# First layer of a conditioned sequence model: four chunks written out in place of an engine loop, and the first chunk's maximum in two halves

**Profile.** The page is one execution under the profiler, slowest core; times in us unless marked ns, Lnnn a source line. Parts: engine busy times, 40 slices in busy tenths (PEclk is TensorE's granted clock), DMA queues, the critical chain, the costliest instruction groups (busy, mean ns, idle before and its releaser), DMA issues. The chain is left out here.

```text
span 910.3 us, 22207 instructions
## 1 busy us (share of the span) xinstructions
PE 831.5 (91%) x9131; PEld 628.3 (69%) x9131; DVE 700.4 (77%) x865; ACT 504.0 (55%) x713; POOL 440.7 (48%) x301
## 2 busy tenths in 40 slices
PE   4789999999999977766899999999999998999996
PEld 3566666676676634655787887878878886777774
DVE  6486886967879896698788888888888866566566
ACT  4453454444535515665776686766876467365451
POOL 4362221323322543477677767777678646541100
PEclk9999999999999979999999999999999999999999
DMA  9324233342334315310000000000000000686771
GB/s 297 112 74 141 93 118 118 93 140 93 118 121 134 109 58 170 115 23 14 2 14 13 14 2 14 14 14 13 2 14 15 13 13 3 152 177 160 183 187 70
DMA packets 59788, 73.47 MB, mean 81 GB/s; under 512 B 20720, under 2 KB 45296, under 8 KB 59120
## 3 DMA queue, kind: packets, MB, share of 16 engines
q1 hardware_dynamic: 59696, 72.15, 28.6%
HBM read 46.57 MB, written 21.36 MB: 75 GB/s over the span
## 5 line engine op out<-in xcount | busy, mean ns | idle before, releaser
L425 PE MATMUL bank<-norm_hi,ff_hi 128*128 128x512 f32 x256 | 108.6, 424 | 5.2 <-ACT f_g L1056 3.2
L927 ACT ACTIVATE g<-bank 128x512 f32<-128x512 f32 x64 | 38.3, 598 | 130.1 <-PE bank L427 130.0
L427 PE MATMUL bank<-norm_hi,ff_lo 128*128 128x512 f32 x256 | 100.1, 391 | 0.0
L426 PE MATMUL bank<-norm_lo,ff_hi 128*128 128x512 f32 x256 | 100.1, 391 | 0.0
L812 POOL TENSOR_TENSOR pT_lo<-pr,pT_hi 128x1024 bf16<-128x1024 f32 x32 | 79.7, 2495 | 27.1 <-ACT pT_hi L1039 27.1
L1284 DVE TENSOR_TENSOR h<-bank,g 128x512 f32<-128x512 f32 x64 | 44.1, 689 | 62.2 <-PE bank L427 62.1
L427 PE MATMUL bank<-norm_hi,k_lo 128*128 128x512 f32 (+1 forms) x256 | 87.0, 340 | 0.0
L1533 DVE TENSOR_TENSOR f_lo<-f_h,f_hi 128x512 fp32r<-128x512 f32 x64 | 73.4, 1147 | 13.7 <-ACT f_hi L1063 13.7
L425 PE MATMUL bank<-norm_hi,k_hi 128*128 128x512 f32 x128 | 62.6, 489 | 4.8 <-DVE up_lo L437 2.4
L1528 DVE TENSOR_TENSOR f_h<-bank,f_g 128x512 f32<-128x512 f32 x64 | 43.8, 684 | 29.7 <-PE bank L427 25.0
L1784 PE MATMUL score<-raw_a,hsd 128*128 128x512 f32 x112 | 60.4, 621 | 5.2 <-ACT raw_b L938 5.2
(11 more groups left out here) (254 smaller groups left out, 2559.3 us busy)
## 6 DMA issues: line engine op xcount, KB each, us to landing
raw_a<-in_genW SPq DMA_DIRECT2D x64, 256.0 KB
generated<-raw_b SPq DMA_DIRECT2D x32, 512.0 KB, 3.0
wd<-generated SPq DMA_DIRECT2D x16, 512.0 KB, 5.7
wu<-generated SPq DMA_DIRECT2D x16, 512.0 KB, 6.8
x<-in_xT SPq DMA_DIRECT2D x8, 512.0 KB, 13.1
vB<-vT SPq DMA_DIRECT2D x64, 64.0 KB
out_T<-o SPq DMA_DIRECT2D x16, 256.0 KB, 6.7
raw_a<-in_upT SPq DMA_DIRECT2D x4, 512.0 KB, 8.3
```

The lines of the kernel that those rows point to most:

```text
L425: nc.tensor.matmul(out_, w_hi, hi, start=start, stop=False)
L426: nc.tensor.matmul(out_, w_hi, lo, start=False, stop=False)
L427: return nc.tensor.matmul(out_, w_lo, hi, start=False, stop=stop)
L927: nc.scalar.activation(g[:, m % 2], bank[2 * (m % 2)][:], ACT.Gelu).then_inc(g_ready, 1)
```

**Old kernel.**

- time, median of 3: 909.55 us
- profiled execution: time: 911.78 us
- profiled execution: span: 910.3 us
- mean granted clock of TensorE: 0.983
- PE busy: 831.5 us (91%)
- DVE busy: 700.4 us (77%)
- ACT busy: 504.0 us (55%)
- POOL busy: 440.7 us (48%)
- PE busy, 96 to 135 us, in the loop: 37.82 of 39.00 us
- PE busy, 235 to 280 us, chunk 6 for the most part: 45.00 of 45.00 us
- first layer's chunks: about 30 to 350 us

**Reference program.**

```python
scale = cond @ norm_w.T + 1.0
ms = jnp.mean(x * x, axis=-1, keepdims=True)
h = x * (scale[:, None, :] * jax.lax.rsqrt(ms + EPS))
u = h @ up_w.T
val, gate = jnp.split(u, 2, axis=-1)
h = val * jax.nn.gelu(gate, approximate=False)
hq = act_quant(h)      # scale = 127 / max|h| of the token; round(h * scale) / scale
wq = weight_quant(down_w)  # scale = 1 / mean|w|; clip(round(w * scale), -1, 1) / scale
y = hq @ wq.T
return y + x
```

**Patch.**

`schedule` has chunks 2 to 5 in a loop of the building program, with constants for chunk and parity, in place of a loop of the engines. The maximum of chunk 0 is taken in two halves, as that of chunk 7 already is: the first four tiles after step 3 of chunk 0, the last four, with a pass that combines the two, at the start of chunk 1. The second and third pass of the weight rounding move from the end of chunk 0 into steps 2 and 3 of chunk 1, and their buffer from half of `h` into the place of `q`.

```diff
--- before.py
+++ after.py
@@ -561,20 +561,17 @@
                 y_ready = sem("l0_y")
                 ysc_ready = sem("l0_ysc")
                 y_done = sem("l0_y_done")
-                wround = h[:, 1, 0:4].rearrange("p m t -> p (m t)")
+                wround = place("wround", [P, 2048], F32, Q_AT)[:]
                 gin_ready = [sem("gin_ready0"), sem("gin_ready1")]
                 gen_psum = sem("gen_psum")
                 gen_act = sem("gen_act")
 
-                def schedule(engine_iter, fori):
+                def schedule(engine_iter):
 
                     engine_iter(0, 0, "cnr")
                     engine_iter(1, 1, "cpnrg")
-                    with fori(1, 3, 1) as i:
-                        for par in range(2):
-                            engine_iter(i * 2 + par, par, "cpynrg")
-                    engine_iter(6, 0, "cpynrg")
-                    engine_iter(7, 1, "cpynrg")
+                    for c in range(2, CHUNKS):
+                        engine_iter(c, c % 2, "cpynrg")
 
                 def early(c, n):
                     return isinstance(c, int) and c < n
@@ -908,7 +905,7 @@
 
                             pass
 
-                        schedule(it0, pool.Fori)
+                        schedule(it0)
                         n, k = norm_of(CHUNKS + 1)
                         pool.wait_ge(val_ready, CHUNKS * 8)
                         split_qkvo(None, pool, raw_a[:], qkvo_hi[:], k0_lo[:], wh_ready, wl_ready)
@@ -985,7 +982,7 @@
                                     n, k = norm_of(c + 2)
                                     n.act_read(act, k)
                                     n.act_root(act, k)
-                        schedule(it0, act.Fori)
+                        schedule(it0)
 
                         def q_part(u):
 
@@ -1367,20 +1364,22 @@
                                 nc.vector.tensor_scalar(diag[:, j, i], ident[:], tok[:, 2 - j, i:i + 1], wscale[:, 3:4] if j else 127.0,
                                                         ALU.mult, ALU.mult).then_inc(diag_ready, 1)
 
-                        def maximum_part():
-
-                            dve.wait_ge(h_ready, CHUNKS * 8 - 4)
-                            dve.wait_ge(r_psum, CHUNKS * 2 - 2)
-                            nc.vector.tensor_reduce(mx_part[:], h[:, 1, 0:4].rearrange("p m t -> p t m"), AX.X, ALU.max,
+                        def maximum_part(c, par):
+
+                            dve.wait_ge(h_ready, c * 8 + 4)
+                            if c > 0:
+                                dve.wait_ge(r_psum, c * 2)
+                            nc.vector.tensor_reduce(mx_part[:], h[:, par, 0:4].rearrange("p m t -> p t m"), AX.X, ALU.max,
                                                     apply_absolute_value=True).then_inc(part_ready, 1)
 
-                        def maximum_rest():
-
-                            dve.wait_ge(h_ready, CHUNKS * 8)
-                            dve.wait_ge(mxT_ready, CHUNKS - 1)
-                            nc.vector.tensor_reduce(mx[:], h[:, 1, 4:8].rearrange("p m t -> p t m"), AX.X, ALU.max,
+                        def maximum_rest(c, par):
+
+                            dve.wait_ge(h_ready, c * 8 + 8)
+                            if c > 0:
+                                dve.wait_ge(mxT_ready, c)
+                            nc.vector.tensor_reduce(mx[:], h[:, par, 4:8].rearrange("p m t -> p t m"), AX.X, ALU.max,
                                                     apply_absolute_value=True).then_inc(part_ready, 1)
-                            dve.wait_ge(part_ready, 2)
+                            dve.wait_ge(part_ready, 4 if c > 0 else 2)
                             nc.vector.tensor_tensor(mx[:], mx[:], mx_part[:], ALU.max).then_inc(mx_ready, 1)
 
                         def quantize(c, par, i):
@@ -1405,18 +1404,18 @@
                                 nc.vector.tensor_tensor(xs, xs, ys[:, t], ALU.add).then_inc(y_done, 1)
 
                         def it0(c, par, what):
-                            if "p" in what:
+                            if "p" in what and "y" not in what and early(c, 2):
+                                maximum_rest(0, 0)
+                            elif "p" in what:
                                 token_max(c - 1, 1 - par)
                             for m in range(MT):
                                 if early(c, 1) and m >= 6:
                                     quantize_weights(m - 6)
-                                if "p" in what and "y" not in what and early(c, 2) and m == 0:
-                                    dve.wait_ge(wq, 6)
                                 if "c" in what:
                                     if m == 0 and "y" in what:
                                         dve.wait_ge(q_ready, c * 4 - 4)
                                     if m == 4 and isinstance(c, int) and c == CHUNKS - 1:
-                                        maximum_part()
+                                        maximum_part(CHUNKS - 1, 1)
                                     gated(c, par, m)
                                 if early(c, 1) and m < 4:
                                     split_weights(None, dve, raw_a[:], up_hi, up_lo, by_tile[4 + m:5 + m], uph_ready, upl_ready, 4 + m)
@@ -1424,9 +1423,8 @@
                                     base_terms(dve, 2)
                                 if early(c, 1) and m == 5:
                                     take_vectors(dve)
-                                if early(c, 1) and m == 7:
-                                    quantize_weights(2)
-                                    quantize_weights(3)
+                                if early(c, 1) and m == 3:
+                                    maximum_part(0, 0)
                                 if "p" in what and "y" not in what and early(c, 2) and m < 2:
                                     shift_vectors(dve, m)
                                 if m == 0 and "y" in what:
@@ -1437,6 +1435,8 @@
                                     scale_pieces(c - 1)
                                 if m == 2 and "p" in what:
                                     place_rows(c - 1)
+                                if "p" in what and "y" not in what and early(c, 2) and m in (2, 3):
+                                    quantize_weights(m)
                                 if m == 2 and "n" in what:
                                     n, k = norm_of(c + 1)
                                     n.dve_scale(dve, k)
@@ -1447,7 +1447,7 @@
                                 if m == 4 and "n" in what:
                                     n, k = norm_of(c + 1)
                                     n.dve_lo(dve, k, 1 - par)
-                        schedule(it0, dve.Fori)
+                        schedule(it0)
 
                         def q_part(u):
 
@@ -1731,7 +1731,7 @@
                             finish_last(CHUNKS - 2)
                             finish_last(CHUNKS - 1)
                         last, (n, k) = CHUNKS - 1, norm_of(CHUNKS + 1)
-                        maximum_rest()
+                        maximum_rest(CHUNKS - 1, 1)
                         token_scales(last, bank[0][:])
                         diagonal(last, 0)
                         q_part(0)
@@ -1845,7 +1845,7 @@
                                 pe.wait_ge(rs_ready, c * 2)
                                 for k in range(4):
                                     down(c, k)
-                        schedule(it0, pe.Fori)
+                        schedule(it0)
 
                         def normed(v):
 
```

**Predicted.** In the first layer TensorE was taken to set the pace, 98% or more busy in nearly every chunk, losing time at chunk starts. 909.55 - 5.5 (maximum) - 5.2 (loop) = 898.9; predicted 899 us, range 896 to 903.

**After the run.** Change in run time: -0.5%.

The changed kernel took 904.61 us, the median of 9 runs (901.82 to 907.04), beside 909.08 us of the kernel before (median of 9, 907.78 to 910.99): a ratio of 0.995, 95% interval 0.9935 to 0.9965. That is faster by 4.5 us. The forecast was 899 us in a range of 896 to 903, a gain of 10.6 us: the right side, and more than twice too much.

A forecast was written before the change was run, and what follows sets the result against it.

The forecast's parts named there:

- writing the loop out: Starts of chunks 2 to 5: table load moves behind the root into idle time, ending TensorE's waits for the copy; 5.2 us.
- the term for chunk 0's maximum: End of chunk 0: splitting the maximum removes TensorE's 3.8 us wait and most of the slow stretch, 1.7 us; 5.5 us.
- 1.7 us of low clock: After TensorE's wait for chunk 0's maximum: generating products and neighbours run slowly at a lower clock; 1.7 us counted as gained.
- The moved rounding passes: 2.7 us move into VectorE's gaps in chunk 1, 1.5 and 3.6 us long; they delay the next chunk's scaling by 1.2 us.
- should reach the end: Whole kernel: nearly all of the summed gain, 5.5 and 5.2 us, lies on TensorE, so it should shorten the final time.

The follow-up runs named there:

- the second comparison: The unchanged whole change timed again against the kernel before: 902.81 us (6 runs), ratio 0.9926; gain 5.8 us by the medians, 6.7 us by the ratio.
- a variant of the changed kernel: The whole change with GpSimd's constants of the attention made after its normalization work of chunk 1: 901.32 us (4 runs), ratio 0.9909 to the kernel before.
- third profile: The kernel before, unchanged, profiled a third time: measured 911.08 us, span 909.6 us.
- second profile after: Profile from the repeat of the unchanged whole change: span 901.1 us; that repeat's median was 902.81 us.

**Why the prediction was right in its direction and wrong in its size.**

**The main cause of the gain is the place of ScalarE's GELU table load.** In the engine loop each of chunks 2 to 5 waited for its gate tile and only then loaded the table, 1.28 us, and TensorE then stood still 1.2 us for the copy behind it: 4.9 us in the four chunks. The forecast took 5.2 us for writing the loop out. The four chunks went from 149.39 to 144.26 us, 5.1 us less, and with the loop written out alone they took 144.16 us and the kernel 905.10 us beside 908.62. With the loop kept and only the table loaded early, by a one-element GELU behind the root, the four chunks took 144.35 us and the kernel 904.53 us beside 909.89. So it is the load's place, and not the branches of the loop, that cost the time; this term was right in mechanism and in size.

The Trainium skill, "ScalarE: Activation LUTs", section "What ACT_TABLE_LOAD costs", gives about 1283 ns for one load, the same for every set; the 1.28 us of every load in these traces agrees. In the same sentence the Trainium skill adds about 1380 ns of drain to every switch. These traces don't show that: in the loop before the load ran from 136.21 to 137.49 us and the GELU started at 137.50. The number of loads in these chunks is the same before and after, and only what they stand behind changed.

**Two steps failed. The first is the term for chunk 0's maximum, 5.5 us, of which 3.5 came.** The forecast took the whole wait of 3.8 us and 1.7 us of low clock as gained. Both went: before, the stretch from 64 to 68 us had a granted clock of 0.79, and after it 1.00. From the trace's stretches of time (us, busy us and instructions of each engine, granted clock, DMA share, GB/s), first before, then after:

```profile
64.00:68.00 4.00, 1.71 (x5) 1.24 (x6) 4.00 (x4) 0.00 (x0) 3.84 (x4) 0.79 0.00 0
```

```profile
64.00:68.00 4.00, 2.15 (x9) 1.07 (x8) 3.93 (x7) 0.14 (x1) 1.82 (x2) 1.00 0.70 217
```

A clock of 0.79 on average is a mixture of the two levels, 2.4 GHz and 1.2 GHz; TensorE had stood idle for 3.8 us just before it went on at 66.29 us. But TensorE is no busier after, 2.15 of 4 us, for it waits again. Chunk 1 fell from 37.00 to 33.46 us, by 3.5 us and not 5.5, because of the new wait of 1.85 us: 3.8 + 1.7 - 1.85 = 3.65 is what these rows add up to, and 3.54 was measured. The timeline after shows where it comes from:

```profile
41.46 3.88 DVE L1372 TENSOR_REDUCE mx_part<-h 128x512 f32<-128x2048 f32 x1
...
53.85 3.88 DVE L1380 TENSOR_REDUCE mx<-h 128x512 f32<-128x2048 f32 x1
57.76 0.69 DVE L1383 TENSOR_TENSOR mx<-mx,mx_part 128x512 f32<-128x512 f32 x1
...
60.54 1.27 POOL L291 TENSOR_TENSOR norm_nt<-norm_mse,norm_y 128x512 f32<-128x512 f32 x1
60.77 1.26 DVE L1316 TENSOR_SCALAR cv<-cv,vec 128x64 f32<-128x64 f32 x2
61.89 2.65 POOL L294 TENSOR_TENSOR norm_nt<-norm_nt,norm_y 128x512 f32<-128x512 f32 x2
...
62.66 0.55 DVE L1336 TENSOR_SCALAR tok<-tok 128x4 f32<-128x4 f32 x1
...
63.46 1.12 DVE L1346 TENSOR_SCALAR pieces<-tok 128x4 fp32r<-128x4 f32 x1
...
64.62 1.28 POOL L298 TENSOR_TENSOR norm_rinv<-norm_y,norm_nt 128x512 f32<-128x512 f32 x1
64.69 1.24 DVE L1346 TENSOR_SCALAR pieces<-tok,wscale 128x4 fp32r<-128x4 f32 x1
...
66.25 0.33 PE L1811 MATMUL score<-ident,pieces 128*128 128x128 f32 x1 [1.85 <-DVE pieces L1348]
```

The halves of the maximum lie where the forecast put them. The chain behind them was not priced: from the scales to `pieces` VectorE runs passes over 4 columns, and two of these now take 1.12 and 1.24 us, each ending with one of GpSimd's four root passes. In the kernel before the long maximum (58.93 to 66.23 us) had put VectorE's small passes behind GpSimd's, which ended at 69.6 us, and the same passes took 0.17 and 0.23 us:

```profile
70.86 0.17 DVE L1349 TENSOR_SCALAR pieces<-tok 128x4 fp32r<-128x4 f32 x1
...
71.14 0.23 DVE L1349 TENSOR_SCALAR pieces<-tok,wscale 128x4 fp32r<-128x4 f32 x1
```

When GpSimd's 6.7 us of constants were moved behind its root passes, so that these ended before the small passes, they fell back to 0.17 and 0.22 us, the wait to 0.4 us, and chunk 1 to 31.46 us. That is 5.5 us under the kernel before: the forecast's size, had VectorE not met GpSimd. The Trainium skill, "SBUF — State Buffer", section "Who interferes with whom", has GpSimd and VectorE share a pair of ports, held by one for a whole instruction, with `tensor_scalar` among VectorE's operations that can need it; the two passes of over 1 us here are of that kind, and they agree.

**The moved rounding passes** cost nothing in chunk 1 that can be told apart: the forecast feared 1.2 us for the next chunk's scaling, and TensorE waited nowhere for it.

**The second step that failed is that the whole gain "should reach the end", a loss behind the layer being put at nothing.** The forecast had reasoned that nearly all of it lies on TensorE. The chunks gave 3.54 + 5.13 = 8.7 us in the trace; the timed medians differ by 4.5 us in one comparison and 5.8 us in the other. So 3 to 4 us of what the chunks of the traces gave are missing in the timed medians (2 us in the second comparison if the ratio, 6.7 us, is taken), as much as the 2.0 us by which the term for the maximum was too large, or more.

The profiled executions seem to say otherwise: their spans differ by 8.6 us, just what the chunks gave. That is luck. The kernel before lost 2.3 us in all three of its profiles to a low clock in chunk 0, behind a wait of 2.4 us that both kernels have, and the changed kernel lost nothing there in either of its two; a variant of the changed kernel with the same code up to there lost it too, so the change did not remove it. Against that, behind the layer the changed kernel's profiled executions took 597.1 and 596.1 us where the kernel before took 594.7 in all three, so 1.4 to 2.4 us of the gain were lost there.

These losses lie where TensorE waits much and its clock falls in some executions. In the first profile after, 2.0 us were lost at the very end: the last two normalization passes start 9.30 us apart, 7.31 us in the first profile before, with a granted clock of 0.78 over the last 18 us where before it was 0.85 over the last 17. But the kernel before does it too: in its third profile the two passes start 8.93 us apart, at a clock of 0.75, and the second profile after has 7.65 us. And the start of the attention, from the root of chunk 7 to the same table load of ScalarE, took 120.2, 120.1 and 118.5 us before and 120.5 and 121.2 us after.

Whether such stretches take the same from most timed executions stays open; only their mean clocks are known. Of the changed kernel those at 0.979 and 0.980 took 906.8 to 907.0 us, and those at 0.981 to 0.987 900.8 to 905.7 us; with the maximum split alone 903.4 to 903.9 us were taken at 0.989 to 0.991 and 910.2 to 912.1 at 0.979. For the kernel before no such order is seen: 907.6 us at 0.979 and 909.9 us at 0.987 both occur. So the missing time is explained in part, and neither that the clock takes the rest of them nor that the change itself makes such stretches more frequent is shown.

**The range**, 896 to 903 us, was too narrow as well: the executions of the changed kernel alone spread over 5 us in one comparison, and the gain was read from one profile.

**What to carry to other kernels.**

Look at what a table load stands behind, not only at how many there are: inside a loop it can end up behind a wait on another engine, and one tiny call of the next function, in idle time, brings it forward without writing the loop out. When work leaves a stretch, price the chain of small passes that now moves into another engine's busy time, since a pass of 0.2 us can become one of 1.2 us beside GpSimd. And where executions of one kernel spread by half a per cent, read a gain from chunk times of several profiles, look in each for stretches of low clock that the other lacks before a difference of two spans is put down to the change, and widen the range for them.

**What the runs showed of the hardware that was not expected.**

- VectorE's `TENSOR_SCALAR` over 128 x 4 elements took 0.17 us with GpSimd idle and 1.12 and 1.24 us while GpSimd ran `TENSOR_TENSOR` passes of 1.3 us each.
- A GELU of one element a partition, 0.20 us, was enough to bring the table load in front of the wait in every chunk of the loop.
- TensorE's clock was at a mean of 0.79 from 64 to 68 us, where the idle 3.8 us ended, and stayed at 1.00 after one of 1.85 us at the same place.
- After one and the same wait of 2.4 us in chunk 0 it fell in five of nine profiled executions, to a mean of 0.67 to 0.81 over 4 us, and stayed at 1.00 in four; the fall cost about 2.3 us.
- One kernel's four executions took 899.42 to 907.29 us while their mean granted clock went from 0.989 to 0.979.
